# Side work of an attention recurrence moved to other thirds of its steps, and GpSimd's table setup moved behind a norm's steps (seven sub-layers in one kernel on 8 cores)

## The chip, the cores and the metric

The kernel runs on the 8 cores of one Trainium2 chip, every core on its own 4 of the 32 sequences (64 tokens of width 128 each, 256 tokens a core), with no traffic between cores. The metric is device time in microseconds of the slowest core, the median of several executions.

## The reference, cut to what matters

```python
x = x + L0_xattn(layernorm(x), ctx, ctx)       # 16 heads, softmax over the 64 best of 64 keys
x = x + L0_ffn(layernorm(x))                   # low rank, GELU
x = x + L1_xattn(layernorm(x), ctx)            # the recurrence, below
x = x + L1_ffn(layernorm(x))                   # mixture: best of 8 experts and a shared one
x = x + L2_xattn(layernorm(x), ctx, ctx)       # mLSTM in parallel form, then a norm over each of 4 heads
x = x + L2_ffn(layernorm(x))                   # quantised linear, depthwise convolution, SiLU, linear
x = x + L3_xattn(ctx, ctx, layernorm(x), mask) # 5 sampled keys and values for each query and head
x = x + L3_ffn(layernorm(x))                   # mixture: 2 of 8 experts and a shared one

def step(carry, x_t):                          # L1_xattn, 64 times in a row
    h, c, attn = carry
    gates = concat([x_t, attn]) @ W_ih.T + b_ih + h @ W_hh.T + b_hh
    i, f, g, o = split(gates, 4)
    c = sigmoid(f) * c + sigmoid(i) * tanh(g)
    h = sigmoid(o) * tanh(c)
    alpha = softmax((h @ Wq.T) . context)      # over the 64 context rows
    attn = tanh(concat([alpha . context, h]) @ Wout.T + b_out)
    return (h, c, attn), attn
```

All of it is float32.

## The kernel before

Everything of a core stays on chip. After the first attention rows are there, the 64 steps of the recurrence (`l_...`) run one after the other, and all other work that can be done by then is laid beside them: the rest of sub-layer 0 for later tokens, the preparation of later weights, and for the first 32 tokens or so of each sequence ("beside", `later_tensor` and its fellows with c = 0) the mixture of sub-layer 1 (`mix4`), the mLSTM (`lstm5`), its norm over heads (`heads5`), the quantised FFN (`ffn6`) and the norms between (`norm4` to `norm7`). What is left runs after step 63.

A step t is one chain over the engines: TensorE adds `w_a` times the last output to the gates (L814, waits for DVE's `l_attn`), ScalarE takes tanh (L875), VectorE makes the cell (`l_uv` L859, `l_tt` L860, `l_ct` L861), ScalarE tanh again (L877), VectorE `l_hm` (L864), TensorE the scores (L825), VectorE the maximum (L866), ScalarE the exponential (L879), TensorE its sum (L838) and the context (L845), VectorE `l_rcp` (L869), ScalarE tanh (`l_y` L882), VectorE the transpose `l_attn` (L871).

Each engine's instructions stand in a fixed order, written in the source. Side work is written as generators that `yield` the number of a third; step t has the thirds 3t, 3t+1 and 3t+2 (below also "(t, 0)", "(t, 1)", "(t, 2)"), and `meanwhile(third)` issues what is due. On TensorE third 0 stands ahead of the score products L825, which wait for `l_hm`; third 1 behind the `w_h` products L835 and ahead of L838, which waits for the exponential; third 2 behind the context products L845 and ahead of the next step's L814. On VectorE third 0 stands behind `l_hm`, third 1 behind `l_rcp` and ahead of `l_attn`, third 2 behind `l_attn` and ahead of the next `l_uv`. Where TensorE has no side work in third 0 or 2 it issues `l_fill` (L808, a bf16 product of zeros, 128x384, that nothing reads): 4 in third 0, 3 in third 2. A table SHORT gives 1 or 2 of them to certain thirds that have side work (steps of the norms).

The thirds come from several tables: `units_early` (sub-layer 0's attention, its values' transposes `a1_turn_values` L338 and its FFN), `A1_PLACES` and `A1_COPIES` (the last six projections of keys, queries and values on TensorE, L293, and VectorE's copies of them, L376), `prepare_tensor` and `prepare_vector` (numbers written by hand; `d7_pre_tensor` L1781 multiplies context rows with the key and value weights of the sampled attention in four groups of four products, `d7_pre_vector` L1787 adds the bias, `b6_weights` L1624 and L1626 quantises FFN weights), and `units_beside`, in which `placed` puts each stage in the next third of the given kind. In `lstm5` a "pick" is one product with a 0/1 matrix (L1490, L1494), "inverse" a reciprocal of 128x66 (L1549, L1551), "h" the product with it (L1553). A norm's steps: centring (L197), square on ScalarE (L214), variance "v" (L201 on TensorE, `lnc_v` L223 on VectorE), an inverse root by Newton steps on GpSimd (L234 to L239), and its spread over channels (L209, copied by L216, used by L228).

GpSimd's order is its source order (`later_gpsimd` behind what is ahead of it). `d7_setup_gpsimd` builds the tables of the sampled attention: `d_fold` (L1807, L1809), `d_sel` (five casts, L1811), a memset of `d_kvb` (L1812), and four products into `d_kvb` (L1817) that wait for the two L1787 of VectorE.

## Time and profile before

| | us |
|---|---|
| median of 3 runs | 505.64 (503.97 to 508.1) |
| the profiled execution | 504.77 |
| its span (core 0, the slowest) | 503.2 |
| spans of the other cores | 496.7 to 501.8 |
| recurrence on core 0, from the first `l_uv` to the last `l_attn` | 50.0 to 345.4 |

In a timeline a row is start, duration, engine, line and operation, and the idle time ahead of it with what ended it. "x8" counts passes (a float32 product is two on TensorE), and matmuls overlap: a row's duration runs to the modelled end of its last pass. PEclk is the granted clock of TensorE, 1.00 being 2.4 GHz and 0.50 being 1.2 GHz.

### The profile page before, as it was taken

The numbers are of one execution on the slowest core, as the hardware profiler recorded it, in microseconds if no ns is written. First come the engines' busy times: TensorE is split into PE (matmuls) and PEld (weight loads), VectorE is DVE, ScalarE is ACT, GpSimd is POOL, SyncE is SP. The second block draws the span as 40 slices with busy tenths as digits, with TensorE's granted clock in tenths as the row PEclk, the third lists the DMA queues.
The fourth block names the chain that finished last, engine by engine and source line by source line (L and its number), as shares of the span: only waits on it lengthen the run. The fifth ranks groups of instructions, "written<-read, shape, count | busy, mean of one in ns | idle before, by whom it ended". The sixth has DMA issues, their size and how long they took to land.

```text
span 503.2 us, 18284 instructions; the slowest of 8 cores (496.7 to 503.2 us)
## 1 busy us (share of the span) xinstructions
PE 388.9 (77%) x7787; PEld 261.7 (52%) x7787; DVE 276.9 (55%) x1066; ACT 165.6 (33%) x587; POOL 57.8 (11%) x183
## 2 busy tenths in 40 slices
PE   3466887777788888799989978786797855674797
PEld 2355455553544554466656544444586743452475
DVE  2321555557575667657754564665264456355754
ACT  2026343332434332323332232343215244352211
POOL 1550014231111005200012002000100000000000
PEclk9695799997899998979995697996579555986999
DMA  8200344332320000000000000000000000000000
GB/s 223 71 4 1 82 117 110 92 92 77 104 74 3 3 3 4 1 3 3 3 4 3 1 3 3 1 3 2 1 1 3 1 2 0 1 1 1 2 0 12
DMA packets 3825, 14.04 MB, mean 28 GB/s; under 512 B 544, under 2 KB 672, under 8 KB 3488
## 3 DMA queue, kind: packets, MB, share of 16 engines
q1 hardware_dynamic: 3744, 12.87, 9.2%
q8 instruction: 62, 1.02, 0.8%
q14 instruction: 19, 0.16, 0.1%
HBM read 12.73 MB, written 0.13 MB: 26 GB/s over the span
## 4 chain that ended last, share of the span: by engine, by line
PE 46%; DVE 27%; ACT 16%; issue 9%; DMA 2%; POOL 0%; SPq 0%; POOLq 0%; DVEq 0%
PE ps L814 5%; PE ps L825 4%; PE ps L808 4%; ACT l_p L879 4%; PE ps L845 4%; DVE l_uv L859 3%; DVE l_pt L868 3%; ACT l_tt L875 3%; DVE l_ct L861 2%; ACT l_tc L877 2%; DVE l_nmax L866 2%; DVE l_tt L860 2%; PE ps L293 2%; DVE l_hm L864 2%; ACT L174 2%
## 5 line engine op out<-in xcount | busy, mean ns | idle before, releaser
L808 PE MATMUL ps<-l_fill 128*128 128x384 bf16 x229 | 56.6, 365 | 1.3 <-ACT ln_r L174 0.8
L825 PE MATMUL ps<-l_cq,l_hm 128*4 128x64 f32 x512 | 20.3, 234 | 25.1 <-DVE l_hm L864 24.9
L859 DVE SCALAR_TENSOR_TENSOR l_uv<-l_tt 128x64 f32<-128x64 f32 x64 | 17.5, 274 | 37.2 <-ACT l_tt L875 37.2
L879 ACT ACTIVATE l_p<-ps,l_nmax 128x65 f32<-128x65 f32 x64 | 20.3, 317 | 53.2 <-DVE l_nmax L866 53.0
L882 ACT ACTIVATE l_y<-ps,l_rcp 128x32 f32<-128x32 f32 x64 | 18.4, 288 | 41.3 <-PE ps L845 41.1
L875 ACT ACTIVATE l_tt<-ps 128x96 f32<-128x96 f32 x64 | 16.1, 251 | 47.3 <-PE ps L814 46.7
L808 PEld LDWEIGHTS ps<-l_fill 128*128 128x128 bf16 x229 | 20.4, 106 | 19.9 <-issue 11.8
L814 PE MATMUL ps<-pack_lstm,l_attn 128*4 128x128 f32 x504 | 27.8, 292 | 3.4 <-DVE l_attn L871 1.7
L800 PE MATMUL ps<-pack_lstm,xn 128*4 128x128 f32 x512 | 28.8, 300 | 1.2 <-DVE xn L182 1.2
L830 PE MATMUL ps<-pack_lstm,l_hm 128*32 128x128 f32 x512 | 29.2, 301 | 0.0
L877 ACT ACTIVATE l_tc<-l_ct 128x4 f32<-128x4 f32 x64 | 13.2, 205 | 47.2 <-DVE l_ct L861 47.2
L867 DVE TENSOR_TENSOR l_ch<-l_cw,ps 128x256 f32<-128x256 f32 x64 | 27.0, 422 | 2.8 <-PE ps L830 2.7
L835 PE MATMUL ps<-pack_lstm,l_hm 128*4 128x128 f32 x504 | 27.8, 294 | 0.0
L866 DVE TENSOR_REDUCE l_nmax<-ps 128x1 f32<-128x65 f32 x64 | 14.4, 225 | 23.5 <-PE ps L825 22.8
L825 PEld LDWEIGHTS ps<-l_cq,l_hm 128*4 128x4 f32 x512 | 7.0, 84 | 34.4 <-DVE l_hm L864 33.6
L871 DVE STREAM_TRANSPOSE l_attn<-l_y 128x32 f32<-128x32 f32 x64 | 13.5, 211 | 20.7 <-ACT l_y L882 19.9
L177 DVE RECIPROCAL ln_r<-ln_r 128x124 f32<-128x124 f32 (+3 forms) x9 | 9.3, 1031 | 27.8 <-ACT ln_r L174 27.8
L234 POOL TENSOR_SCALAR lnc_y<-lnc_v 64x2 int32<-64x2 int32 (+3 forms) x9 | 1.7, 187 | 196.8 <-DVE lnc_v L223 196.8
L838 PE MATMUL ps<-l_sum,pack_lstm 128*4 128x1 f32 x512 | 13.6, 166 | 13.3 <-ACT l_p L879 13.1
L845 PE MATMUL ps<-l_ch,l_pt 128*4 128x32 f32 x1024 | 20.2, 199 | 4.4 <-DVE l_pt L868 0.3
L838 PEld LDWEIGHTS ps<-l_sum,pack_lstm 128*4 128x4 f32 x512 | 7.2, 85 | 29.1 <-ACT l_p L879 26.9
L1973 ACT ACTIVATE shared<-ps,pack_mid 128x512 f32<-128x512 f32 x20 | 13.4, 686 | 12.7 <-PE ps L1867 12.4
(397 smaller groups left out, 866.1 us busy)
## 6 DMA issues: line engine op xcount, KB each, us to landing
pack_moe<-in_moe SPq DMA_DIRECT2D x16, 433.0 KB, 3.5
pack_lstm<-in_lstm SPq DMA_DIRECT2D x1, 1634.5 KB, 15.6
pack_attn<-in_attn SPq DMA_DIRECT2D x1, 1048.5 KB, 8.5
pack_mid<-in_mid SPq DMA_DIRECT2D x2, 485.5 KB, 3.8
pack_mid<-in_mid SPq DMA_DIRECT2D x2, 485.0 KB, 3.5
pack_first<-in_first SPq DMA_DIRECT2D x1, 448.0 KB, 3.5
pack_ffn<-in_ffn SPq DMA_DIRECT2D x1, 402.5 KB, 9.5
out_x<-pack_first SPq DMA_DIRECT2D x1, 128.0 KB, 1.7
```

Source lines behind the costliest of these rows:

```text
L800: nc.tensor.matmul(g[32 * j:32 * j + B], xn[:, t:TOK:T], w_x[:, j, :], start=True, stop=False)
L808: nc.tensor.matmul(ps[:, SC, 128:128 + FILL], l_fill16[:, 0:128], l_fill16[:, 0:FILL], start=True, stop=True)
L814: mm = nc.tensor.matmul(g[32 * j:32 * j + B], l_attn[:, t - 1, 0:B], w_a[:, j, :], start=False, stop=True)
L825: mm = nc.tensor.matmul(score[32 * j:32 * j + B, 0:T], l_hm[:, cut(j, B)], l_cq[:, cut(j, T)], start=False, stop=True)
L830: mm = nc.tensor.matmul(hpart[t % 2][32 * b:32 * b + 32], l_h[:, b:b + 1].broadcast_to([128, 32]), v["wout_h"], start=True, stop=True)
L835: nc.tensor.matmul(g[32 * j:32 * j + B], l_h, w_h[:, j, :], start=False, stop=False)
L845: mm = nc.tensor.matmul(ctxt[t % 2][32 * j:32 * j + B], l_pt[:, 32 * k:32 * k + B], l_ch[:, k, cut(j, 32)], start=k == 0, stop=k == 1)
L859: nc.vector.scalar_tensor_tensor(l_uv[:, :, :], l_tt[:, 0:2, :], 1.0, l_tt[:, 2:5:2, :], ALU.add, ALU.mult).wait_op(l_tanh_ready, t + 1, G ...
L866: nc.vector.tensor_reduce(l_nmax[:, :], score, AX.X, ALU.max, negate=True).wait_op(l_scored, t + 1, GE).then_inc(l_max_ready, 1)
L867: nc.vector.tensor_tensor(l_ch[:, :, :], l_cw[:, :, :], spread(hpart[t % 2], 1, 2), ALU.add).wait_op(l_hp_ready, t + 1, GE).then_inc(l_ch_ ...
L875: nc.scalar.activation(l_tt[:, 0:3, :].rearrange("p a b -> p (a b)"), gates_of(t)[:, 0:96], ACT.Tanh, scale=0.5).wait_op(l_gates_ready, t ...
L879: nc.scalar.activation(l_p[:, :], score, ACT.Exp, bias=l_nmax[:, :], accum_out=l_sum[:, :]).wait_op(l_max_ready, t + 1, GE).then_inc(l_exp ...
```

## The change

It alters when side work is issued, not what is computed.

- The projections 4 and 5 of `A1_PLACES` go from (10, 0) and (13, 0) to (9, 2) and (10, 2), their copies on VectorE from (11, 1) and (13, 1) to the same two thirds.
- The values' transposes of the second round (two L338) go from (13, 2) to (12, 0), behind the FFN's "out" product. The two fills that SHORT gave to (12, 0) go.
- The four groups L1781 go from (30, 2), (31, 0), (31, 2), (32, 0) to (31, 0), (32, 0), (33, 0), (34, 0), and VectorE's two L1787 from (31, 2), (32, 2) to (32, 1), (34, 1); two quantising steps move from third 1 to third 2 of steps 32 and 33.
- GpSimd's `d7_setup_gpsimd` goes from ahead of norm 4's Newton steps to behind them.
- Picks 0 and 7 go out of third 1 of steps 49 and 50 into third 2; pick 3 goes from (49, 2) to (50, 0), pick 6 from (50, 0) to (50, 2), pick 8 (L1494) from (50, 2) to (51, 0).
- The second reciprocal goes from (53, 0) to (52, 2), "h" from (53, 1) to (53, 0), and the heads' norm begins in (53, 1), not (53, 2), with a fill in (53, 2) and (54, 2).

In all 222 fills are issued, 229 before.

```diff
             for part in (1, 2):
-                if part == 2:
-                    last = A1_COPIES[-1]
                 for h in ROUNDS[part]:
-                    put((2, [("values", h)]), (0, [("scores", h)]), ...
+                    if h != ROUNDS[2].start:
+                        put((2, [("values", h)]))
+                    put((0, [("scores", h)]), ...
-        A1_PLACES = (9, 15, 21, 26, 30, 39)
-        A1_COPIES = (10, 16, 22, 26, 34, 40)
+        A1_PLACES = (9, 15, 21, 26, 29, 32)
+        A1_COPIES = (10, 16, 22, 26, 29, 32)
...
                     if which == 1:
                         yield from f2_tensor(pe, u, part)
+                        if part == 1:
+                            a1_turn_values(pe, ROUNDS[2].start)
...
-            norm, norm_heads = ((1, (0,)), (2, ("v",)), (2, (1,))), ((2, (0, "v")), (2, (1,)))
+            norm = (1, (0,)), (2, ("v",)), (2, (1,))
...
-                (1, [("pick", 0)]), (2, [("pick", 1), ("pick", 2), ("pick", 3)]), (0, [("pick", 4), ("pick", 5), ("pick", 6), ("bias", 0)]), (1, [("pick", 7), ("causal", 0)]),
-                (2, [("pick", 8), ("bias", 1), ("exp", 0)]), (0, [("causal", 1)]), (1, [("c", 0), ("exp", 1)]), (2, ["en", ("c", 1)]),
-                (0, [("sums", 0), ("sums", 1)]), (1, ("absn", "n")), (2, [("inverse", 0)]), (0, [("inverse", 1)]), (1, ("h",)))
-            put("heads5", *norm_heads)
+                (2, [("pick", 0), ("pick", 1), ("pick", 2)]), (0, [("pick", 3), ("pick", 4), ("pick", 5), ("bias", 0)]), (1, [("causal", 0)]),
+                (2, [("pick", 6), ("pick", 7), ("bias", 1), ("exp", 0)]), (0, [("pick", 8), ("causal", 1)]), (1, [("c", 0), ("exp", 1)]), (2, ["en", ("c", 1)]),
+                (0, [("sums", 0), ("sums", 1)]), (1, ("absn", "n")), (2, [("inverse", 0), ("inverse", 1)]), (0, ("h",)))
+            put("heads5", *norm)
...
-            for at, which, half in ((92, 0, 0), (93, 0, 1), (95, 1, 0), (96, 1, 1)):
+            for at, which, half in ((93, 0, 0), (96, 0, 1), (99, 1, 0), (102, 1, 1)):
```

(The same diff in `prepare_vector`, SHORT and GpSimd's list is told by the points above.) `d7_setup_gpsimd` itself is unchanged:

```python
for k in range(NK):
    nc.gpsimd.tensor_copy(d7_sel[:, k, :, :], spread(d7_fold[:, k:NK * HH:NK], 2, T)).then_inc(d7_sel_ready, 1)
pstep(pool, nc.gpsimd.memset(d7_kvb[:, :, :, :, :, :], 0.0))
for s, (rows, ready) in enumerate(((d7_kr, d7_kr_ready), (d7_vr, d7_vr_ready))):
    pool.wait_ge(ready, 1)
```

TensorE's order from the end of step 30 into step 31, before (L209 spreads a norm's factor, L1781 are the key and value products, L808 a fill, L814 opens the next step):

```order
L845 MATMUL ps<-l_ch,l_pt 4x32 x8
L209 MATMUL ps<-pack_first,lnc_y 128x64 x2
L1781 MATMUL ps<-pack_mid,pack_first 64x128 x4
L808 MATMUL ps<-l_fill 128x384
L814 MATMUL ps<-pack_lstm,l_attn 4x128 x4
L800 MATMUL ps<-pack_lstm,xn 4x128 x4
L802 MATMUL ps<-l_bias,l_ones 4x128 x4
L822 MATMUL ps<-l_colmask,l_rowmask 32x65 x4
L1781 MATMUL ps<-pack_mid,pack_first 64x128 x4
L825 MATMUL ps<-l_cq,l_hm 4x64 x4
```

and in the changed kernel, whose lines stand 3 further on (L848 is L845, L1784 is L1781, L811 a fill, L817 is L814):

```order
L848 MATMUL ps<-l_ch,l_pt 4x32 x8
L209 MATMUL ps<-pack_first,lnc_y 128x64 x2
L811 MATMUL ps<-l_fill 128x384
L817 MATMUL ps<-pack_lstm,l_attn 4x128 x4
L803 MATMUL ps<-pack_lstm,xn 4x128 x4
L805 MATMUL ps<-l_bias,l_ones 4x128 x4
L825 MATMUL ps<-l_colmask,l_rowmask 32x65 x4
L1784 MATMUL ps<-pack_mid,pack_first 64x128 x4
L828 MATMUL ps<-l_cq,l_hm 4x64 x4
```

The first group has left third 2 of step 30; the one in third 0 of step 31 is now the first, and the others follow one step apart, ahead of the score products.

TensorE's order in step 53, before (L838 and L845 end the step's exponential and context, L197 and L201 are the heads' norm):

```order
L835 MATMUL ps<-pack_lstm,l_hm 4x128 x4
L838 MATMUL ps<-l_sum,pack_lstm 4x1 x4
L845 MATMUL ps<-l_ch,l_pt 4x32 x8
L197 MATMUL ps<-l_h,pack_mid 128x132
L201 MATMUL ps<-pack_mid,ln_q 66x4 x2
L814 MATMUL ps<-pack_lstm,l_attn 4x128 x4
```

and changed (L838 is here the `w_h` product, L841 the sum):

```order
L838 MATMUL ps<-pack_lstm,l_hm 4x128 x4
L197 MATMUL ps<-l_h,pack_mid 128x132
L841 MATMUL ps<-l_sum,pack_lstm 4x1 x4
L848 MATMUL ps<-l_ch,l_pt 4x32 x8
L201 MATMUL ps<-pack_mid,ln_q 66x4 x2
L811 MATMUL ps<-l_fill 128x384
L817 MATMUL ps<-pack_lstm,l_attn 4x128 x4
```

L197 now stands in third 1, and ScalarE squares its result before the context products.

GpSimd's order from the end of the last early norm (64 rows) to norm 4 (66 rows), before:

```order
L239 TENSOR_TENSOR lnc_y<-lnc_t,lnc_y 64x2
L1807 COPY d_fold<-pack_first 120x40
L1809 TENSOR_TENSOR d_fold<-d_fold,pack_first 120x40 x2
L1811 CAST d_sel<-d_fold 120x512 x5
L1812 MEMSET d_kvb 128x1024
L1817 TENSOR_SCALAR d_kvb<-shared 64x32x8 x4
L234 TENSOR_SCALAR lnc_y<-lnc_v 66x2
```

and changed, from norm 4 to norm 5:

```order
L239 TENSOR_TENSOR lnc_y<-lnc_t,lnc_y 66x2
L1810 COPY d_fold<-pack_first 120x40
L1812 TENSOR_TENSOR d_fold<-d_fold,pack_first 120x40 x2
L1814 CAST d_sel<-d_fold 120x512 x5
L1815 MEMSET d_kvb 128x1024
L1820 TENSOR_SCALAR d_kvb<-shared 64x32x8 x4
L234 TENSOR_SCALAR lnc_y<-lnc_v 66x2
```

The whole setup now follows norm 4's factor, so that it no longer runs from step 30 to 33 but from step 34 on.

## Rows read from the trace of the kernel before

**Rows 1.** The page: chain that ended last, share of the span by engine.

```profile
PE 46%; DVE 27%; ACT 16%; issue 9%; DMA 2%; POOL 0%; SPq 0%; POOLq 0%; DVEq 0%
```

**Rows 2.** Windows of core 0: stretch, length, busy of five engines, PEclk, DMA share, GB/s.

```profile
262.00:292.00 30.00, 28.59 (x489) 17.67 (x492) 15.86 (x73) 8.61 (x41) 2.53 (x12) 0.60 0.01 2
```

**Rows 3.** Timeline of core 0, VectorE's `l_uv` of steps 46 and 52.

```profile
261.52 0.23 DVE L859 SCALAR_TENSOR_TENSOR l_uv<-l_tt 128x64 f32<-128x64 f32 x1 [0.21 <-ACT l_tt L875]
...
291.96 0.23 DVE L859 SCALAR_TENSOR_TENSOR l_uv<-l_tt 128x64 f32<-128x64 f32 x1
```

**Rows 4.** Timeline of core 0, end of step 34, TensorE and VectorE.

```profile
209.93 0.40 PE L814 MATMUL ps<-pack_lstm,l_attn 128*4 128x128 f32 x8
209.64 0.21 DVE L871 STREAM_TRANSPOSE l_attn<-l_y 128x32 f32<-128x32 f32 x1 [0.53 <-ACT l_y L882]
210.68 0.23 DVE L859 SCALAR_TENSOR_TENSOR l_uv<-l_tt 128x64 f32<-128x64 f32 x1 [0.21 <-ACT l_tt L875]
```

**Rows 5.** Timeline of core 0, end of step 30, TensorE and VectorE.

```profile
190.60 1.12 PE L1781 MATMUL ps<-pack_mid,pack_first 128*64 128x128 f32 x8
192.08 0.61 PE L814 MATMUL ps<-pack_lstm,l_attn 128*4 128x128 f32 x8
190.48 0.21 DVE L871 STREAM_TRANSPOSE l_attn<-l_y 128x32 f32<-128x32 f32 x1 [0.17 <-ACT l_y L882]
```

**Rows 6.** The same place on core 3.

```profile
189.77 0.66 PE L1781 MATMUL ps<-pack_mid,pack_first 128*64 128x128 f32 x8
190.63 0.40 PE L814 MATMUL ps<-pack_lstm,l_attn 128*4 128x128 f32 x8
189.65 0.21 DVE L871 STREAM_TRANSPOSE l_attn<-l_y 128x32 f32<-128x32 f32 x1 [0.18 <-ACT l_y L882]
```

**Rows 7.** Timeline of core 0, end of step 53, TensorE, VectorE and ScalarE.

```profile
300.51 0.40 PE L814 MATMUL ps<-pack_lstm,l_attn 128*4 128x128 f32 x8
299.47 0.21 DVE L871 STREAM_TRANSPOSE l_attn<-l_y 128x32 f32<-128x32 f32 x1 [0.34 <-ACT l_y L882]
299.78 0.28 ACT L214 ACTIVATE ln_q<-ps 128x132 f32<-128x132 f32 x1 [0.34 <-PE ps L197]
```

**Rows 8.** Timeline of core 0, step 13 into 14, TensorE and VectorE.

```profile
112.00 0.44 PE L338 MATMUL ps<-pack_first,shared 128*128 128x128 f32 x2
112.53 0.29 PE L814 MATMUL ps<-pack_lstm,l_attn 128*4 128x128 f32 x4
111.91 0.21 DVE L871 STREAM_TRANSPOSE l_attn<-l_y 128x32 f32<-128x32 f32 x1 [0.21 <-ACT l_y L882]
113.28 2.15 DVE L859 SCALAR_TENSOR_TENSOR l_uv<-l_tt 128x64 f32<-128x64 f32 x1 [0.70 <-ACT l_tt L875]
```

**Rows 9.** Timeline of core 0, steps 30 to 33, GpSimd, and VectorE's `l_uv` and bias addition.

```profile
190.66 2.85 POOL L1811 CAST d_sel<-d_fold 120x512 bf16<-120x512 f32 x5
201.88 1.77 POOL L1817 TENSOR_SCALAR d_kvb<-shared 64x256 f32<-64x256 f32 x2 [1.95 <-DVE shared L1787]
193.04 0.54 DVE L859 SCALAR_TENSOR_TENSOR l_uv<-l_tt 128x64 f32<-128x64 f32 x1 [1.75 <-ACT l_tt L875]
201.07 0.65 DVE L1787 TENSOR_TENSOR shared<-ps,pack_mid 128x512 f32<-128x512 f32 x1
201.96 0.39 DVE L859 SCALAR_TENSOR_TENSOR l_uv<-l_tt 128x64 f32<-128x64 f32 x1 [0.24 <-ACT l_tt L875]
```

**Rows 10.** Timeline of core 0, end of step 52, VectorE.

```profile
295.34 0.52 DVE L1549 RECIPROCAL l_n<-l_n 128x66 f32<-128x66 f32 x1
296.22 0.23 DVE L859 SCALAR_TENSOR_TENSOR l_uv<-l_tt 128x64 f32<-128x64 f32 x1 [0.36 <-ACT l_tt L875]
```

**Rows 11.** Timeline of core 0, start of step 51, TensorE, and VectorE's `l_hm`.

```profile
287.17 1.46 PE L808 MATMUL ps<-l_fill 128*128 128x384 bf16 x4
288.73 0.40 PE L825 MATMUL ps<-l_cq,l_hm 128*4 128x64 f32 x8
288.02 0.17 DVE L864 SCALAR_TENSOR_TENSOR l_hm<-l_ot,l_tc 128x4 f32<-128x4 f32 x1 [0.18 <-ACT l_tc L877]
```

More of the change, by code:

```diff
@@ L557, in units_early @@
             for part in (1, 2):
-                if part == 2:
-                    last = A1_COPIES[-1]
                 for h in ROUNDS[part]:
-                    put((2, [("values", h)]), (0, [("scores", h)]), (1, [("max", h, 0)]), (2, [("max", h, 1), ("sub", h, 0)]), (0, [("sub", h, 1)]), (1, [("exp", h), ("copied", h)]), (2, [("sums", h)]),
+                    if h != ROUNDS[2].start:
+                        put((2, [("values", h)]))
+                    put((0, [("scores", h)]), (1, [("max", h, 0)]), (2, [("max", h, 1), ("sub", h, 0)]), (0, [("sub", h, 1)]), (1, [("exp", h), ("copied", h)]), (2, [("sums", h)]),
                         (0, [("inverse", h)]), (2, [("turn", h)]), (0, [("attend", h)]))
@@ L629, in early_tensor @@
                 for h in ROUNDS[part]:
-                    yield u["values", h]
-                    a1_turn_values(pe, h)
+                    if h != ROUNDS[2].start:
+                        yield u["values", h]
+                        a1_turn_values(pe, h)
                     yield u["scores", h]
@@ L2047, in build @@
         for part in (1, 2):
-            SHORT[EARLY["p", part]] = SHORT[EARLY["out", part]] = 2
+            SHORT[EARLY["p", part]] = SHORT[EARLY["out", 2]] = 2
             for which in (1, 2):
                 SHORT[EARLY["var", part, which]] = SHORT[EARLY["done", part, which]] = 1
-        for stage in ("norm4", "norm5", "norm7"):
+        for stage in ("norm4", "norm5", "heads5", "norm7"):
             SHORT[UNITS[0][stage]["v"]] = SHORT[UNITS[0][stage][1]] = 1
@@ L2138, in later_gpsimd @@
             lnc_gpsimd(pool, ln_index(0, 0), na)
+            d7_setup_gpsimd(pool)
             lnc_gpsimd(pool, ln_index(0, 1), na)
@@ L2189, in prepare_vector @@
                 b6_weights(dve, k, part)
-            yield 95
-            d7_pre_vector(dve, 0)
             yield 96
@@ L2194, in prepare_vector @@
             yield 97
+            d7_pre_vector(dve, 0)
+            yield 98
             b6_weights(dve, 1, 1)
-            yield 98
+            yield 101
+            b6_weights(dve, 1, 2)
+            yield 103
             d7_pre_vector(dve, 1)
-            yield 100
-            b6_weights(dve, 1, 2)
         def merged(*works):
@@ L2287, in _ @@
             lnc_gpsimd(pool, 6, sizes[2])
-            d7_setup_gpsimd(pool)
             later_gpsimd(pool)
@@ L2303, in _ @@
             l_gates_x(0).then_inc(l_gates_ready, 1)
-            rest, meanwhile, pending = in_thirds(merged(early_tensor(pe), project_tensor(pe), prepare_tensor(pe)), later_tensor(pe, 0))
+            rest, meanwhile, pending = in_thirds(merged(early_tensor(pe), project_tensor(pe), prepare_tensor(pe), later_tensor(pe, 0)))
             for t in range(T):
```

## The prediction, written before the changed kernel ran

> **What bounds the kernel now.** I read the chain of waits first: it is split over TensorE, VectorE and ScalarE, with GpSimd and DMA at almost nothing [rows 1]. So no engine is full; the length is that of one chain, and in the recurrence (295 of the 503 us of core 0) that chain goes round all three engines 64 times. Side work costs time only where it is still running when the chain comes back to its engine. The second view is therefore the timeline round the end of a step, and the reader is to look at one distance: from the start of `l_attn` to the start of L814, which waits for it. In step 34, where a norm's spread and one fill stand in third 2, L814 starts 209.93 - 209.64 = 0.29 us behind `l_attn` [rows 4]. That is the undisturbed distance; what is longer elsewhere is what third 2 holds up. The third view is the granted clock by windows: from 262 to 292 it was 0.60 on core 0 [rows 2], and the six steps from the `l_uv` at 261.52 to that at 291.96 took 30.44 us, 5.07 each [rows 3]. From the `l_uv` at 201.96 [rows 9] to that at 210.68 [rows 4] two steps took 8.72 us, 4.36 each, so the low clock costs about 0.7 us a step. Last I went through VectorE's `l_uv`, 0.23 us when nothing disturbs it [rows 3], for longer ones.
>
> The sum below is made against the profiled execution (504.77 us, span 503.2). The median of the runs shown, 505.64, is 0.87 us above it, and I carry the difference over to that median. About 1%, 5 us, is what a measurement of this kernel can tell from no change.
>
> **Key products out of third 2 of step 30.** The first group of L1781 stands ahead of L814. On core 0 L814 starts 192.08 - 190.48 = 1.60 us behind `l_attn`, 1.31 more than undisturbed [rows 5]; on core 3 it is 190.63 - 189.65 = 0.98, so 0.69 more [rows 6]. The difference is the clock: the same eight passes took 1.12 us on the one and 0.66 on the other. Afterwards only the norm's spread and a fill stand there, as in step 34. The gain lies between 0.69 and 1.31; I take 1.0, as I can't tell which clock the slowest core will have there. The groups come back in third 0 of steps 31 to 34, ahead of L825, which waits for `l_hm` anyway: in two of these (33, 34) they take the place of four fills, which are longer (1.46 us at the low clock [rows 11] against 1.12), and in the others the place holds a group or fills already. Cost nothing; if the cover fails at the low clock, 0.5 at one step (see the picks below for such a place).
>
> **Heads' norm one third earlier.** In step 53 third 2 holds a whole chain: L197, ScalarE's square L214 at 299.78, L201, and L814 at 300.51, 1.04 us behind `l_attn` at 299.47 [rows 7], so 0.75 late. Moved, L197 runs while TensorE waits for the exponential, the square is done before the context is, and third 2 keeps L201 and a fill. That is the pattern of the other norms. "h" and L197 need their inputs a step-third earlier, which is why the second reciprocal moves too. I take 0.75, with 0.5 and 0.9 as ends.
>
> **Second reciprocal into third 2 of step 52.** The first runs 295.34 to 295.86, the next `l_uv` starts at 296.22 [rows 10]. Two in a row end at about 295.34 + 2 x 0.52 = 296.38: `l_uv` is 0.16 late. Cost 0.16 (0 to 0.25). What was in (53, 0) waits for nothing there.
>
> **Values' transposes out of third 2 of step 13.** L814 comes 112.53 - 111.91 = 0.62 behind `l_attn`, 0.33 late [rows 8]. But the next `l_uv`, started at 113.28, lasts 2.15 us, because GpSimd is in the middle of a run of mLSTM setup products that started before and whose start is set by the norm of step 12, not by this place. An earlier `l_uv` waits longer and ends with that run. I take 0, and 0.33 as the upper end.
>
> **Projections 4 and 5 one and two steps earlier.** Third (8, 2) has this pair of product and copy already, so I take 0 for (9, 2) and (10, 2). The nearest row with a cost is that of L338: 0.33 for a 0.44 us group [rows 8]; two such are the lower end, -0.66. Fills come in where they leave.
>
> **GpSimd's setup.** Before, it lies beside steps 30 to 33 and lengthens two `l_uv`: 0.54 and 0.39 us for 0.23 [rows 9], together 0.47, which go. But it is not gone: it follows norm 4's last Newton step, which must have ended by the spread of step 34, so its five casts (2.85 us [rows 9]) begin at about 210 and lie on step 35 with `l_uv` at 210.68 [rows 4], and the four products (0.88 each, half of the 1.77 [rows 9]) on step 36. In a step VectorE has three small operations on the chain with both inputs in SBUF (`l_uv`, `l_tt`, `l_hm`). With 0.31 for each of two in step 35 and 0.16 for one in step 36, as at the two lengthened ones, the new price is 0.78. Ends: 0, if all fall into gaps or the memset; three whole casts (0.57 each) and one whole product (0.88), 2.6, if each just misses.
>
> The Trainium skill, "SBUF — State Buffer", section "Who interferes with whom", has this as a rule: a VectorE instruction with two SBUF inputs contends with a GpSimd instruction that reads SBUF, and whoever is first holds the shared ports for its whole instruction. The trace agrees as far as it goes: 0.54 us for an `l_uv` beside the casts [rows 9]. By the rule the move removes no contention, it changes which steps pay, and since steps 35 and 36 also carry the router's small operations it may pay more.
>
> **VectorE's moved operations.** L1787 (0.65 us [rows 9]) now stands between `l_rcp` and `l_attn` in steps 32 and 34, where step 34 has 0.53 us of idle time [rows 4]: up to 0.12 late each. A shorter one in step 32 goes out to third 2. I take a loss of 0.1 for both (0 to 0.24). In step 33 a quantising step now stands ahead of `lnc_v` of norm 4 and delays its Newton steps by its length; they feed a spread more than two thirds later. I take 0, with -0.4 as the other end.
>
> **Picks.** In third 0 of step 51 four fills at the low clock run to about 288.6, and L825 starts at 288.73 though `l_hm` ended at 288.02 + 0.17 = 288.19 [rows 11]: 0.54 behind it. In their place stands one product of 132 columns. The same move takes a pick out of third 1 of step 50, where L838 follows, and puts two short ones into third 2 for a longer one. I take 0.45 (0 to 0.55, as it is there only at the low clock).
>
> **The sum.** Gains 1.0 + 0.75 + 0.47 + 0.45 = 2.67, losses 0.16 + 0.78 + 0.1 = 1.04, net 1.63 us. The profiled execution would be 504.77 - 1.63 = 503.1, the median 505.64 - 1.63 = 504.0. With the ends that are likely together (0.69 to 1.31 for step 30, 0 to 1.6 for GpSimd) this forecast alone reaches from 502.3 to 505.5.
>
> **Rivals.**
> - *The gains are swallowed.* For it speaks step 14: what a step wins ahead of a GpSimd run is given back there [rows 8], and after step 34 such a run stands. Against it: step 53 has no such run behind it. Then step 30 and the two `l_uv` (1.47) are given back beside steps 35 and 36, while the 0.78 is in that already, and 0.75 + 0.45 - 0.16 - 0.1 = 0.94, less projections at about 0.5, stay: about 505.2.
> - *GpSimd's new place costs its upper end.* 2.6 in place of 0.78: 504.0 + 1.8 = 505.8, just slower than before. Against it: no lengthened `l_uv` beside casts or table products shows more than 0.31 extra. It decides if the `l_tt` and `l_hm` of step 35 are lengthened like `l_uv`.
> - *The low clock is met in more steps.* Seven fills go, and what TensorE does in steps 9 to 13, 31 to 34 and 50 to 54 is rearranged. A step at the low clock costs 5.07 - 4.36 = 0.7 [rows 2 to 4]. Six more on the slowest core are 4.2: 504.0 + 4.2 = 508.2, slower than before; it decides from three steps on (3 x 0.7 = 2.1 is more than 1.63). For it: core 0 and core 3 run the same code with different clocks at step 30 [rows 5, 6], so it takes little to shift a stretch. Against: the fills that go are replaced by real products.
> - *The low clock is met in fewer.* The same mechanism turned round: L1781 at 1.12 us is at the low clock, and if its stretch goes, and with it some of 262 to 292, six steps are 4.2 the other way: 504.0 - 4.2 = 499.8.
>
> **Chances.** Forecast 0.50, swallowed 0.17, GpSimd's upper end 0.07, more low clock 0.13, less low clock 0.13. Faster by over 1% (below 500.6) needs the last one, or a forecast helped by it: 0.12. Slower by over 1% (above 510.7) needs about ten more steps at the low clock: 0.03. Within 1%: 0.85. The range leaves out the far half of each clock case: 500.0 to 507.2.
>
> **What would show each step right or wrong.** In the changed profile L814 at the end of step 30 should come about 0.3 us behind `l_attn`, on every core, and the same at the end of step 53. The `l_uv` of steps 31 and 33 should be 0.23 us, and longer ones should appear in steps 35 and 36. The `l_uv` of step 14 should end together with GpSimd's run as before, so steps 9 to 14 together are no shorter. The `l_uv` of step 53 should be a little late behind two reciprocals. L825 of step 51 should follow `l_hm` at once. I am wrong if the steps outside these change by more than the net sum: then the clock decides, to be seen in the windows by core; or if the L1781 in third 0 make L825 late; or if the casts stretch not one but three operations of step 35.

## The result, and the profile after

The changed kernel takes 502.26 us (median, 500.67 to 505.52); the kernel before, run beside it, 504.92 (502.07 to 508.1). The ratio is 0.9955, 95% interval 0.9935 to 0.9975: 2.3 us less, 1.3 to 3.3. Forecast were 1.63 us less. The gain is under 1%, but clear of the noise.

That the sum fits does not mean that its terms do. I took the start of every `l_uv` on all eight cores of both profiles. A step is the time from its `l_uv` to the next, and "all" is from the first `l_uv` to the last `l_attn`. The mean over the cores, stretch by stretch, is (us):

```
steps              9-15   16-29  30-33  34-36  37-45  46-51  52-56  57-62   all
before            35.77   60.74  19.40  15.00  38.91  28.66  23.54  25.89   291.9
changed           34.72   60.86  19.16  16.99  38.84  28.85  21.51  25.89   290.9
```

Where nothing was moved (37 to 45, 57 to 62) the two agree. Two stretches win 3 us together, one loses 2. The profiles of one kernel differ by some tenths here: the six profiles that have the changed kernel's instructions in steps 9 to 15 (its own and five of those below) take 34.44 to 35.38 there, and the kernel before with the heads' part alone, which has the old order there, takes 34.83 where the kernel before took 35.77. So only part of the 1.05 us of that stretch comes from the change.

The mean over the cores wins 1.0 us in the recurrence and 1.3 us in the whole span of the two profiles (499.3 to 498.1), while the slowest core wins 2.5 (503.2 to 500.7). So about half of what the metric shows is not shorter steps, but cores that lie closer together: over the executions whose cores are on record the slowest lies 2.7 us above the mean in the changed kernel, and 3.4 to 3.9 in the kernel before. Why isn't shown.

In single steps, at the full clock: step 53 took 5.04 us and takes 4.20; step 52 took 4.27 and takes 4.42; step 30 took 4.97 and takes 4.96; step 34 took 4.29 and takes 4.60. Where the end of step 30 was at the low clock throughout, L814 came 2.07 behind `l_attn` and L817 comes 1.43 behind it.

Timeline of the changed kernel, core 0, end of step 53 (its lines stand 3 further on than before; compare [rows 7]):

```profile
293.45 0.49 PE L197 MATMUL ps<-l_h,pack_mid 128*128 128x132 f32 x2
...
294.41 0.38 PE L201 MATMUL ps<-pack_mid,ln_q 128*66 128x4 f32 x4
294.64 0.32 PE L811 MATMUL ps<-l_fill 128*128 128x384 bf16 x1
295.12 0.40 PE L817 MATMUL ps<-pack_lstm,l_attn 128*4 128x128 f32 x8
```

```profile
294.85 0.21 DVE L874 STREAM_TRANSPOSE l_attn<-l_y 128x32 f32<-128x32 f32 x1 [0.52 <-ACT l_y L885]
```

L817 starts 0.27 us behind `l_attn`, where L814 started 1.04 behind it: the chain of the norm is gone from the path. The price stands one step earlier, at the two reciprocals:

```profile
290.63 0.52 DVE L1552 RECIPROCAL l_n<-l_n 128x66 f32<-128x66 f32 x1
291.19 0.57 DVE L1554 RECIPROCAL l_n<-l_n 128x66 f32<-128x66 f32 x1
291.67 0.16 DVE L862 SCALAR_TENSOR_TENSOR l_uv<-l_tt 128x64 f32<-128x64 f32 x1
```

Step 30, by contrast, still ends late. TensorE and VectorE of core 0 (compare [rows 5] and [rows 6]):

```profile
186.92 0.66 PE L209 MATMUL ps<-pack_first,lnc_y 64*128 64x64 f32 x4
187.51 0.34 PE L811 MATMUL ps<-l_fill 128*128 128x384 bf16 x1
188.35 0.40 PE L817 MATMUL ps<-pack_lstm,l_attn 128*4 128x128 f32 x8 [0.50 <-DVE xn L228]
```

```profile
187.39 0.21 DVE L874 STREAM_TRANSPOSE l_attn<-l_y 128x32 f32<-128x32 f32 x1 [0.17 <-ACT l_y L885]
187.91 0.29 DVE L228 TENSOR_TENSOR xn<-ps,ln_r 128x128 f32<-128x128 f32 x1 [0.31 <-ACT ln_r L216]
```

The key products are gone, and L817 now idles 0.50 us for VectorE's L228, which writes the next tokens' normalised rows. The wait belongs to L803 (the x part of the gates), but the main loop puts it ahead of the whole step, so it holds L817 too. It stood there in the kernel before as well. On its core 3, which had the full clock, L228 ended 190.47 - 189.65 = 0.82 us behind `l_attn`, and L814 started 0.16 after that (compare [rows 6]):

```profile
190.18 0.29 DVE L228 TENSOR_TENSOR xn<-ps,ln_r 128x128 f32<-128x128 f32 x1 [0.31 <-ACT ln_r L216]
```

The new place of GpSimd's setup, steps 34 to 36 on core 0 (compare [rows 9]):

```profile
207.11 2.88 POOL L1814 CAST d_sel<-d_fold 120x512 bf16<-120x512 f32 x5
209.93 0.95 POOL L1815 MEMSET d_kvb<- 128x1024 f32 x1
211.10 3.62 POOL L1820 TENSOR_SCALAR d_kvb<-shared 64x256 f32<-64x256 f32 x4 [0.22 <-POOL d_kvb L1815]
```

```profile
208.17 0.23 DVE L862 SCALAR_TENSOR_TENSOR l_uv<-l_tt 128x64 f32<-128x64 f32 x1 [0.58 <-ACT l_tt L878]
208.43 0.48 DVE L863 SCALAR_TENSOR_TENSOR l_tt<-l_uv 128x32 f32<-128x32 f32 x1
...
209.43 0.58 DVE L867 SCALAR_TENSOR_TENSOR l_hm<-l_ot,l_tc 128x4 f32<-128x4 f32 x1 [0.18 <-ACT l_tc L880]
```

Two of the step's three two-input operations are held by the casts, 0.29 and 0.41 us over their usual 0.19 and 0.17, on six cores just so, on two with some hundredths on `l_uv` besides. The products hold almost nothing (0.05 us, on one core): on four cores, this one among them, the last has ended before `l_uv` of step 36, and on three it is well under way. On core 2 (a product takes 0.85 us; this row joins the last two, which start at 216.52 and 217.44):

```profile
216.52 1.77 POOL L1820 TENSOR_SCALAR d_kvb<-shared 64x256 f32<-64x256 f32 x2
```

```profile
217.97 0.23 DVE L862 SCALAR_TENSOR_TENSOR l_uv<-l_tt 128x64 f32<-128x64 f32 x1 [1.41 <-ACT l_tt L878]
```

Step 35 takes 6.76 us on core 0. Before, it took 5.09 on three cores and up to 5.8 on the others; 0.70 is the casts, the rest the clock, which fell during or before this step on all eight cores (granted 0.50 to 0.88 over the step). By windows of core 0, before and then changed:

```profile
203.00:217.00 14.00, 11.33 (x248) 7.26 (x248) 8.65 (x41) 4.61 (x22) 2.40 (x10) 0.91 0.01 2
```

```profile
203.00:217.00 14.00, 12.03 (x200) 8.00 (x200) 8.61 (x38) 3.77 (x18) 9.39 (x21) 0.63 0.01 3
```

### The profile page after: what moved, and what is told of

Its sections match the earlier page's. It is cut to its first block, busy times and chain, and to the rows that moved or that the text cites. A ratio compares the mean times of both kernels' runs of the same rounds, so it can differ in the third digit from the quotient of the medians.

```text
span 500.7 us, 18271 instructions; the slowest of 8 cores (495.5 to 500.7 us)
## 1 busy us (share of the span) xinstructions
PE 389.4 (78%) x7780; PEld 261.7 (52%) x7780; DVE 276.6 (55%) x1066; ACT 165.4 (33%) x587; POOL 57.5 (11%) x183
## 3 DMA queue, kind: packets, MB, share of 16 engines
q8 instruction: 62, 1.02, 0.8%
## 4 chain that ended last, share of the span: by engine, by line
PE 46%; DVE 27%; ACT 16%; issue 9%; DMA 2%; POOL 1%; POOLq 0%; SPq 0%; DVEq 0%
PE ps L817 5%; PE ps L811 4%; PE ps L828 4%; ACT l_p L882 4%; PE ps L848 4%; DVE l_uv L862 3%; DVE l_pt L871 3%; ACT l_tt L878 3%; PE ps L293 2%; DVE l_ct L864 2%; ACT l_tc L880 2%; DVE l_nmax L869 2%; DVE l_tt L863 2%; DVE l_hm L867 2%; DMA pack_attn<-in_attn 2%
## 5 line engine op out<-in xcount | busy, mean ns | idle before, releaser
L811 PE MATMUL ps<-l_fill 128*128 128x384 bf16 x222 | 55.9, 369 | 1.2 <-ACT ln_r L174 0.8
L828 PE MATMUL ps<-l_cq,l_hm 128*4 128x64 f32 x512 | 20.2, 234 | 24.2 <-DVE l_hm L867 24.0
L862 DVE SCALAR_TENSOR_TENSOR l_uv<-l_tt 128x64 f32<-128x64 f32 x64 | 16.4, 256 | 35.8 <-ACT l_tt L878 35.7
L817 PE MATMUL ps<-pack_lstm,l_attn 128*4 128x128 f32 x504 | 28.0, 298 | 2.8 <-DVE l_attn L874 1.4
L803 PE MATMUL ps<-pack_lstm,xn 128*4 128x128 f32 x512 | 29.2, 306 | 1.2 <-DVE xn L182 1.2
L811 PEld LDWEIGHTS ps<-l_fill 128*128 128x128 bf16 x222 | 20.0, 107 | 19.1 <-issue 11.0
L838 PE MATMUL ps<-pack_lstm,l_hm 128*4 128x128 f32 x504 | 28.4, 299 | 0.0
L828 PEld LDWEIGHTS ps<-l_cq,l_hm 128*4 128x4 f32 x512 | 7.0, 84 | 34.1 <-DVE l_hm L867 33.2
L848 PE MATMUL ps<-l_ch,l_pt 128*4 128x32 f32 x1024 | 20.2, 199 | 4.9 <-DVE l_pt L871 0.3
L841 PE MATMUL ps<-l_sum,pack_lstm 128*4 128x1 f32 x512 | 13.6, 165 | 12.2 <-ACT l_p L882 12.0
L841 PEld LDWEIGHTS ps<-l_sum,pack_lstm 128*4 128x4 f32 x512 | 7.2, 85 | 28.9 <-ACT l_p L882 26.8
```

What stands on the lines that cost most here:

```text
L803: nc.tensor.matmul(g[32 * j:32 * j + B], xn[:, t:TOK:T], w_x[:, j, :], start=True, stop=False)
L811: nc.tensor.matmul(ps[:, SC, 128:128 + FILL], l_fill16[:, 0:128], l_fill16[:, 0:FILL], start=True, stop=True)
L817: mm = nc.tensor.matmul(g[32 * j:32 * j + B], l_attn[:, t - 1, 0:B], w_a[:, j, :], start=False, stop=True)
L828: mm = nc.tensor.matmul(score[32 * j:32 * j + B, 0:T], l_hm[:, cut(j, B)], l_cq[:, cut(j, T)], start=False, stop=True)
L838: nc.tensor.matmul(g[32 * j:32 * j + B], l_h, w_h[:, j, :], start=False, stop=False)
L848: mm = nc.tensor.matmul(ctxt[t % 2][32 * j:32 * j + B], l_pt[:, 32 * k:32 * k + B], l_ch[:, k, cut(j, 32)], start=k == 0, stop=k == 1)
```

## The experiments

Times differ by little between the variants, and the intervals of most overlap. So each verdict rests on step lengths and rows, and the times are told with their intervals. "Ratio" is to the kernel before. Where it helps I add the mean span of all eight cores over its executions, less that of the kernel before measured beside it; it scatters less than the slowest core, and its 95% interval is about 0.5 us either way (0.6 to 0.8 for the last three kernels). One part of the diff isn't told by the list of the change: TensorE's later side work was chained behind the early and preparing work, and is now merged with it by third, as norm 4 begins between the groups in (33, 0) and (34, 0).

**The heads' part alone, on the kernel before.**

```diff
-                (0, [("sums", 0), ("sums", 1)]), (1, ("absn", "n")), (2, [("inverse", 0)]), (0, [("inverse", 1)]), (1, ("h",)))
-            put("heads5", *norm_heads)
+                (0, [("sums", 0), ("sums", 1)]), (1, ("absn", "n")), (2, [("inverse", 0), ("inverse", 1)]), (0, ("h",)))
+            put("heads5", *norm)
```

> The kernel before with one part of the change alone: both reciprocals in (52, 2), the product in (53, 0), the heads' norm from (53, 1), one fill in (53, 2) and (54, 2). Theory: this part carries most of the gain. L814 at the end of step 53 comes about 0.3 us behind l_attn, step 53 takes 4.2 us in place of 5.04, step 52 about 4.42 in place of 4.27: 0.7 us less on every core at the full clock, and up to 2 us less with the low-clock steps 54 to 56, which cores 1, 4, 0 and 6 had before and none has after. Time 1 to 2 us below the kernel before. Rival (the clock stretches of steps 54 to 56 come from something else, or move by chance): steps 52 and 53 win 0.7, steps 54 to 56 still take up to 5.5 us on half the cores, time 0.7 us below or no difference to be seen.

Measured: ratio 0.9969 (0.9942 to 0.9996). Step 52 is 4.42 and step 53 4.20 on every core. Steps 52 to 56 take 21.50 us on six cores and 22.45 on two, 21.74 in the mean against 23.54. The part gives 0.69 us for certain. The low-clock step 55 (5.5 us on half the cores before) is rarer but not gone: in the twelve other profiles with this part the mean of steps 52 to 56 was 21.5 to 22.2. So the theory holds in the sure part, and the rest is a tendency of about 1 us (0.6 to 1.4) with one profile of the kernel before to stand against. In the mean span this part alone wins 1.4 us.

**GpSimd's casts back ahead of norm 4, its memset and products behind.**

```diff
+            d7_tables_gpsimd(pool)      # d_fold and the five d_sel casts
             lnc_gpsimd(pool, ln_index(0, 0), na)
-            d7_setup_gpsimd(pool)
+            d7_setup_gpsimd(pool)       # the memset and the four products
```

> The changed kernel, but GpSimd's d_fold and d_sel casts stand ahead of norm 4's Newton steps as in the kernel before; only the memset and the four products are behind them. Theory (casts that read SBUF hold VectorE's two-input operations of step 35): l_tt and l_hm of step 35 are 0.19 and 0.17 us again, not 0.48 and 0.58, so step 35 is 0.7 us shorter and the l_uv of step 31 is 0.3 us longer: 0.4 us gained, if the four products then hold nothing; if they move onto step 35 they hold one or two operations by up to 0.9 each, and nothing is gained. Rival (step 35 grew from 5.1 to 5.8 us on most cores to 6.8 because of the clock): step 35 stays at 6.1 or more on all cores though no operation of VectorE is lengthened.

Measured: ratio 0.9948 (0.9924 to 0.9972). `l_tt` and `l_hm` of step 35 are at their usual length; step 35 takes 5.09 to 5.30 on six cores and 6.7 on the two whose clock had fallen in step 34. Steps 34 to 36 take 15.07 in the mean, not 16.99. The stalls moved to step 31 (0.45 to 0.63 for `l_uv`, or 0.49 for `l_tt`, on seven cores), where 30 to 33 take 0.2 more. The theory's 0.7 is there, and more: with the stalls out of step 35 the granted clock stayed at 1.00 in it on five cores and at 0.91 on a sixth, which neither theory had said. The other profiles agree. In the seven kernels whose casts lie on step 35 the granted clock over that step was below 1.00 on all 56 cores (0.98 at most); in the seven others it was 1.00 on 29 of 56. So the low clock comes with the casts on step 35; by what way isn't shown. The mean span is 2.0 us below the kernel before, against 1.4 for the heads' part alone.

**The wait behind L817.**

```diff
                 mm.then_inc(l_gates_ready, 1)
+            for part in (1, 2):
+                if t + 1 == RANGE_0[part][0]:
+                    pe.wait_ge(ln_done, 2 * part + 3)
             if t + 1 < T:
                 l_gates_x(t + 1)
```

> The changed kernel, with TensorE's wait for the next tokens' normalised rows (ln_done, which stands ahead of L817 of steps 15 and 31) put behind L817 and ahead of L803, the first product that reads them. Theory (after L1784 left step 30, L817 waits for VectorE's L228 instead): L817 at the end of step 30 comes 0.3 us behind l_attn, not 0.96, and step 30 takes 4.3 us at the full clock in place of 4.96; 0.6 us gained on each core. Step 14 ends as before, since its l_uv is held by GpSimd. Rival (the delay is the L209 products and the fill themselves, at the clock that is granted): L817 stays 0.8 us or more behind l_attn.

Measured: ratio 0.9978 (0.9946 to 1.0011). The end of step 30 on core 4, TensorE, then VectorE (this kernel's `l_attn` is L877):

```profile
187.81 0.34 PE L811 MATMUL ps<-l_fill 128*128 128x384 bf16 x1
188.08 0.40 PE L817 MATMUL ps<-pack_lstm,l_attn 128*4 128x128 f32 x8
188.65 0.41 PE L803 MATMUL ps<-pack_lstm,xn 128*4 128x128 f32 x8 [0.17 <-DVE xn L228]
```

```profile
187.69 0.21 DVE L877 STREAM_TRANSPOSE l_attn<-l_y 128x32 f32<-128x32 f32 x1 [0.18 <-ACT l_y L888]
```

L817 comes 0.39 behind `l_attn`, and the wait stands at L803, off the path. So it is on the three cores at the full clock, where step 30 takes 4.39 us and step 31 4.26. On the four at the low clock L817 comes 1.02 behind, in place of 1.43, and step 30 takes 5.31 to 5.47. Steps 30 to 33 take 17.96 in the mean against 19.16. The theory holds; the time alone would not have shown it.

**The quantising step of step 33 back in third 1.**

```diff
-            yield 101
+            yield 100
             b6_weights(dve, 1, 2)
```

> The changed kernel, with the quantising step L1629 of step 33 back in third 1, so that it no longer stands ahead of lnc_v of norm 4. Theory (it delays the Newton steps and with them L209, which ends step 34): L209 of step 34 follows L848 at once, step 34 takes 4.29 us in place of 4.60 at the full clock, and GpSimd's setup starts 0.4 us earlier: 0.3 us gained. Rival (VectorE's L1790 of 0.67 us in third 1 of step 34, which ends at l_attn, is the cause): step 34 stays at 4.6.

Measured: ratio 0.9981 (0.9954 to 1.0008). Step 34 takes 4.29 us again, so L1790 between `l_rcp` and `l_attn` costs nothing. But GpSimd is 0.4 us earlier, and now `l_uv` of step 35 meets the casts as well:

```profile
208.60 0.68 DVE L862 SCALAR_TENSOR_TENSOR l_uv<-l_tt 128x64 f32<-128x64 f32 x1 [0.21 <-ACT l_tt L878]
209.31 0.49 DVE L863 SCALAR_TENSOR_TENSOR l_tt<-l_uv 128x32 f32<-128x32 f32 x1
...
210.32 0.57 DVE L867 SCALAR_TENSOR_TENSOR l_hm<-l_ot,l_tc 128x4 f32<-128x4 f32 x1 [0.18 <-ACT l_tc L880]
```

Step 35 takes up to 7.23. What step 34 wins, step 35 gives back on most cores: the forecast 0.3 us came to 0.2 over steps 34 to 36 (16.76 against 16.99), and the mean span is no shorter than that of the kernel before (0.2 longer).

**The early part undone** (projections 4 and 5, transposes, fills of (12, 0) as before).

> The changed kernel with the early part undone: projections 4 and 5 and their copies in their old thirds, the values' transposes in (13, 2), the two fills of (12, 0) back. Theory of the prediction: step 13 takes 4.62 us in place of 4.36 at the full clock, step 14 is shorter by as much since l_uv ends with the l_k run, and step 10 is 0.9 longer on some cores as before; steps 9 to 15 together 0 to 1 us longer, time not to be told from the changed kernel's. Rival: steps 9 to 15 stay as in the changed kernel to within 0.2 on the mean of the cores.

Measured: ratio 0.9969 (0.9945 to 0.9994). Step 13 is 4.62 again and step 14 6.98 in place of 7.17 on core 0: 11.60 and 11.53 together, as forecast. Steps 9 to 15 take 35.14 in the mean against 34.72, a difference smaller than that between profiles of one and the same order, so the 0 to 1 us forecast and the rival can't be told apart. Only step 10 can. It takes 5.16 to 5.72 us on four cores, where 4.27 is usual at the full clock; its mean is 4.88, against 4.27 to 4.55 with the new order. TensorE of core 0 in it:

```profile
98.12 0.39 PE L814 MATMUL ps<-pack_lstm,l_attn 128*4 128x128 f32 x4
99.05 0.28 PE L814 MATMUL ps<-pack_lstm,l_attn 128*4 128x128 f32 x2 [0.54 <-issue]
```

In the middle of L814 it stands still, waiting for nothing that the profile shows. Such a gap in L814 of step 10, 0.5 to 1.1 us of idle time, stood in all four kernels with the old order of this part, on one to five of the eight cores (in the kernel before on cores 0 to 2), and in none of the ten with the new order.

**The first key products back in (30, 2).**

```diff
-            for at, which, half in ((93, 0, 0), (96, 0, 1), (99, 1, 0), (102, 1, 1)):
+            for at, which, half in ((92, 0, 0), (96, 0, 1), (99, 1, 0), (102, 1, 1)):
```

> The changed kernel with the first group of key products back in (30, 2), four fills in (31, 0) in its place. My prediction took 1.0 us for its removal (0.69 at the full clock, 1.31 at the low one); then step 30 takes 5.65 us or more at the full clock. Theory now: L817 waits for VectorE's L228 (xn), which ends 0.82 us behind l_attn's start, so at the full clock the group costs 0.16 at most and step 30 takes 4.97 us as in both kernels; at the low clock about 0.7 more than the changed kernel's 5.2.

Measured: ratio 0.998 (0.9955 to 1.0005). Step 30 is 4.97 and 4.98 on the two cores at the full clock, 5.71 to 6.52 at the low one (5.16 to 6.36 without). Steps 30 to 33 together are no longer: 19.04 in the mean, 19.16 without. On core 0:

```profile
190.16 0.66 PE L1784 MATMUL ps<-pack_mid,pack_first 128*64 128x128 f32 x8
190.75 0.34 PE L811 MATMUL ps<-l_fill 128*128 128x384 bf16 x1
191.01 0.40 PE L817 MATMUL ps<-pack_lstm,l_attn 128*4 128x128 f32 x8
```

L817 follows the fill, 0.16 us behind the end of L228 (190.56 + 0.29). The group costs nothing at the full clock, because what it delays waits for L228 anyway. Where the whole end of the step is at the low clock, L817 comes 2.07 behind `l_attn` with it and 1.43 without, 0.64 less.

**Three fills more in (33, 0) and (34, 0).**

```diff
+        SHORT[99] = SHORT[102] = 3
```

> The changed kernel with three fills more in (33, 0) and in (34, 0), ahead of the key products that took the place of four. Theory A (the fills kept the clock up; without them it falls in steps 34 to 36): step 35 falls from 6.8 to 5.8 on most cores. Theory B (the clock falls there for another reason, such as VectorE's held operations leaving TensorE idle, or simply in its own rhythm): step 35 stays at 6.7 or more; L828 of steps 33 and 34 comes up to 0.6 later at the low clock.

Measured: ratio 0.9975 (0.9952 to 0.9999). Step 35 is 6.79 on four cores and 6.0 to 6.55 on the others, against 6.45 to 6.85: mostly theory B. Three more fills in each of these thirds don't keep the clock up.

**The picks back in their old thirds.**

> The changed kernel with the picks back in their old thirds. Theory of the prediction: four fills stand in (51, 0) again, at the low clock they hold L828 of step 51 by 0.5 us, and steps 49 to 51 are 0.45 us longer on the mean of the cores. Rival (clock): steps 46 to 51 differ between cores by 1 to 2 us in both, and the mean moves by less than 0.2 or the other way, since pick 6 and 7 together in third 2 of step 50 cost what the fills did.

Measured: ratio 0.9964 (0.9934 to 0.9993). Steps 46 to 51 take 28.93 in the mean against 28.85. The move works where I looked: in the changed kernel L828 of step 51 starts at 283.37, 0.05 behind the end of `l_hm`, and with the picks undone it is 0.53 or 0.54 behind on all eight cores. But it is paid back twice at L817. At the end of step 50 L817 comes 0.59 behind `l_attn` on seven cores, where it was 0.27 with the picks undone: the rival's picks 6 and 7. And the clock is still low at the end of step 51, where three fills hold it:

```profile
285.21 1.14 PE L811 MATMUL ps<-l_fill 128*128 128x384 bf16 x3
286.29 0.61 PE L817 MATMUL ps<-pack_lstm,l_attn 128*4 128x128 f32 x8
```

`l_attn` starts at 285.67, so L817 is 0.62 behind it. With the picks undone the clock is back by then, the three fills take 0.65, and step 51 takes 4.91 us, not 5.07. The rival holds: 0.49 is won, 0.32 and 0.35 are lost.

**All three edits together** (casts ahead of norm 4, the wait, the quantising step), **and the same with GpSimd's whole setup behind norm 7.**

```diff
             lnc_gpsimd(pool, ln_index(0, 0), na)
-            d7_setup_gpsimd(pool)
...
             lnc_gpsimd(pool, ln_index(0, 4), nb)
+            d7_setup_gpsimd(pool)
```

> The changed kernel with the three edits together that were run alone: casts ahead of norm 4's Newton steps and only the memset and products behind, TensorE's wait behind L817, the quantising step back in third 1. Theory (each edit acts in its own step): steps 30 to 33 take 17.3 to 18.6 us in place of 19.2, steps 34 to 36 14.2 to 15 in place of 17.0, time 2 us below the changed kernel and near the kernel with the setup last. Rival (what is won is given back, as when the quantising step alone went back and the casts then met l_uv too): steps 34 to 36 stay above 16.

> The changed kernel with three edits: GpSimd's whole setup behind norm 7's Newton steps (the last GpSimd work before, ending at 357 us; the tables are first read at about 375), TensorE's wait behind L817, and the quantising step back in third 1 of step 33. Theory: no two-input operation of VectorE is lengthened in steps 31 to 36, step 34 takes 4.29 us, step 35 5.09 at the full clock in place of 6.8 at the low one, and step 30 4.4 in place of 4.96: 2 to 3 us below the changed kernel, of which the setup beside the tail gives back at most 0.5. Rival (the low clock in steps 34 and 35 comes from the products that took the fills' places in 33 and 34): step 35 is 0.7 us shorter, but stays over 5.8 on most cores, and the time is 1 us or less below the changed kernel.

Measured: 0.9947 (0.9924 to 0.997) for the first, 0.9901 (0.9873 to 0.9929) for the second, whose interval lies below the changed kernel's: 499.69 us. The first falls short of its forecast: steps 30 to 33 take 18.97, where 17.3 to 18.6 was said, steps 34 to 36 15.20 (14.2 to 15), and by the ratios the time is 0.4 us below the changed kernel, not 2. In it `l_tt` and `l_hm` of step 35 are still held, now by the products, by 0.09 and 0.21, and on seven cores one or two operations of step 31 by up to 0.4 each. In the second no operation in steps 16 to 63 is lengthened by GpSimd, steps 30 to 33 take 17.99 and 34 to 36 14.90, and the stretch behind the recurrence is as long as ever (157.4 to 159.5 us; 157.4 to 158.0 in the changed kernel). Step 35 is 5.09 on the two cores at the full clock and 5.30 to 5.38 on four more, and the time is 2.7 us below the changed kernel by the ratios, as forecast. Of the 2.2 us between the two kernels 1.3 is in these steps; the rest is clock in others, and may be chance.

**Gaps between GpSimd's `l_k` products**, on the kernel with the setup last.

```diff
                     nc.gpsimd.tensor_tensor(l5_k[:, i, h:h + 1], ..., ALU.mult).then_inc(l5_set, 1)
+                    pool.wait_ge(l5_set, 4 + NH * i + h)
```

> The kernel with the setup last (and the wait behind L817, the quantising step in third 1), with one edit more: GpSimd waits for each of its eight l_k products before it issues the next. Theory (l_uv of step 14 waits 2.4 us because the products follow one another with no gap, so VectorE gets in only behind the last): with gaps l_uv waits for one product, at most 0.4 us; step 14 takes 5.4 us or less in place of 7.2 on the cores where l_uv met the run, steps 9 to 15 take 32.5 to 33.5 in place of 34.2, and the values' transposes' and the projections' moves can at last be seen; 1 to 2 us below the kernel with the setup last. Rival (steps 14 and 15 are long because of the clock and their own side work): they stay above 6 though l_uv is short.

Measured: ratio 0.9886 (0.9852 to 0.9919), 499.37 us. GpSimd's run is longer, 4.22 us for 2.90, and `l_uv` no longer waits for its end. Core 0, changed kernel, and then this one:

```profile
111.10 2.41 DVE L862 SCALAR_TENSOR_TENSOR l_uv<-l_tt 128x64 f32<-128x64 f32 x1 [0.44 <-ACT l_tt L878]
```

```profile
111.02 0.44 DVE L865 SCALAR_TENSOR_TENSOR l_uv<-l_tt 128x64 f32<-128x64 f32 x1 [0.44 <-ACT l_tt L881]
```

Step 14 takes 4.34 to 5.42 in place of 6.14 to 7.25, and steps 9 to 15 32.96 in the mean against 34.16. The theory holds in the steps. In time 1 to 2 us were forecast against the kernel with the setup last, and by the ratios it is 0.8, within both intervals; the mean span says 1.0 (4.7 below the kernel before, against 3.6).

**The other moves left out**, with the same edits.

> The kernel before with the heads' norm part of the change, and the same three edits as the best kernel so far (GpSimd's setup last, the wait behind L817, gaps between the l_k products): the other moves of the change are left out (key products in (30, 2), early part, picks). Theory (the gains of the other moves were covered by GpSimd's run in step 14 and by VectorE's xn in step 30; with the covers gone they count): step 30 takes 0.6 to 1.3 us more than in the kernel with the same edits on the changed one, step 13 0.3 more, step 10 up to 0.9 more; 1 to 2 us above it. Rival (those moves are worth nothing in any setting): the two are the same to within 0.3 us in steps 9 to 15 and 30 to 33 at the same clock, and in time.

Measured: ratio 0.9894 (0.986 to 0.9927), 500.36 us. Against the kernel just before, steps 30 to 33 are 1.07 us longer in the mean and 9 to 15 0.65, as the theory says; but steps 34 to 36 are 0.77 shorter (step 35 is 5.09 on seven cores) and 46 to 51 0.57. At the end of step 30 the wait now hides nothing: at the low clock L814 comes 2.07 behind `l_attn`, and L817 of the kernel just before 1.02. No core of this profile had the full clock there. In time 1 to 2 us were forecast and 0.4 is measured by the ratios, not to be told from nothing; both kernels' mean spans lie 4.7 us below the kernel before. So the moves count in their own steps once their covers are gone, and no gain of theirs is shown in the time. That the clock takes it back in later steps fits these two profiles, but isn't shown.

## Why the prediction came out as it did

- *Key products out of third 2 of step 30: 1.0 us.* This step failed. It said that afterwards only the norm's spread and a fill stand there. The main loop's wait for `ln_done` stands there too; with it the move is worth 0 at the full clock and up to 0.64 at the low one, and steps 30 to 33 as a whole are no longer with the group back. The row on which it could have been seen is L228's, which ended 0.82 us behind `l_attn` in the kernel before. With the wait moved, the difference is 1.07 us (the last two kernels, both mostly at the low clock).
- *Heads' norm: 0.75.* Measured 0.84.
- *Second reciprocal: 0.16.* Measured 0.15.
- *Values' transposes: 0*, since the `l_k` run swallows it. Step 13 won 0.26 and step 14 lost 0.2; and when the run had gaps, steps 9 to 15 became shorter.
- *Projections: 0.* Missed on the good side: step 10 lost its gap in L814, 0.9 to 1.2 us on the three cores that had it, 0.3 in the mean of all. I had no term for a gap that waits for nothing.
- *GpSimd's setup: 0.47 won, 0.78 lost.* The stalls came to 0.70, near the forecast, but on other operations: `l_tt` and `l_hm` of step 35 and not `l_uv`, and almost none in step 36. Missed was the clock, which fell with them and made the loss in steps 34 to 36 about 2 us. The upper end (whole casts of 0.57, a whole product of 0.88) was too high as well. Over all 14 profiles the casts never held `l_uv`, `l_tt` or `l_hm` by more than 0.46 us and the products never by more than 0.25, though a cast lasts 0.61 and a product 0.85; an operation that began over 0.46 us after the start of the latest cast, or over 0.25 after that of the latest product, wasn't held at all. The Trainium skill ("SBUF — State Buffer", section "Who interferes with whom") has the shared ports held for the whole instruction by whoever is first. Here the measurement differs: `l_uv` of step 36 on core 2 started 0.53 us into a product of 0.85 and took its usual 0.23 (durations on GpSimd are rough in a profile). By the same section of the Trainium skill a GpSimd instruction that only writes SBUF holds no such operation. The traces agree: 30 operations of this kind began beside the memset, and none was longer.
- *VectorE's moved operations.* L1790 cost nothing, where I took 0.1; the quantising step ahead of `lnc_v`, where I took 0 with -0.4 as the end, cost 0.31.
- *Picks: 0.45.* Right at L828, and given back at L817 of the same step. The term was worth 0.
- Not in the sum: steps 54 to 56 were at the full clock on all cores, 1.2 us in the mean of the cores of these profiles.
- *The price of a step at the low clock, 0.7,* compared steps 46 to 51 with steps 33 and 34. Within one and the same step it is more (see the end).
- *The narrow range.* 0.69 to 1.31 for step 30 and 0 to 1.6 for GpSimd give 502.9 to 505.1, not 502.3 to 505.5.

The sum came out by luck: a missed gain (steps 10 and 54 to 56) stood against a missed loss (clock in step 35) and two gains that were not there (step 30, picks). Stretch by stretch the forecast was a gain of 1.47 in steps 30 to 33, a loss of 0.78 and most of the 0.1 in 34 to 36, and gains of 0.45 in 46 to 51 and 0.59 in 52 to 56. Measured were gains of 0.24 and 2.03 in the first and last of these, and losses of 1.99 and 0.19 in the middle two; steps 9 to 15, where the forecast was 0, won 1.05, part of it chance. That the slowest core won more than the mean wasn't in the forecast either. The rival of more low clock was true of one stretch, that of less low clock of another. What sets the clock in a given step stays open: with the same instructions, cores of one profile differ by up to 1.5 us in step 30, and three more fills in each of two steps did not decide it in step 35.

## What to carry to other kernels

Before work is taken from in front of an instruction, list everything that this instruction waits for, and put a wait on the first instruction that needs it, not at the head of a loop. Where VectorE's small two-input operations are on the path, keep long GpSimd runs off that stretch altogether: moving them only chooses which steps pay. Take the best part alone as well: the heads' part by itself won 1.4 us in the mean span, and the changed kernel with the quantising step back, measured beside the same executions of the kernel before, nothing. And judge a move of some tenths by step lengths at one clock; in the metric no single edit to the changed kernel could be told from it.

## What the runs showed that I had not expected

- `l_uv` lasted 2.41 us behind a run of eight `l_k` products of 0.39 us each which follow one another without a gap (started 0.36 apart); with a wait between them it waited for one, 0.21 us. Behind the casts, also issued without waits (0.61 each, 0.56 apart), it got in after one. Why the one run lets VectorE in and the other doesn't isn't shown.
- The gap in L814 of step 10 (0.5 to 1.1 us idle; the step 0.9 to 1.5 us longer) depends on the order of the instructions ahead of it, and differs from core to core with the same instructions. What TensorE does in it wasn't found.
- What the low clock costs differs from step to step: step 35 took 5.1 us at the full clock with no stall, and 6.7 at the low one; step 30 of the changed kernel 4.96 and 6.36.
